# A transformer block on one core: the input of 13 of 16 batches is loaded transposed and normalised in that layout, under a new instruction order

## The diff under test

For batches 3 to 15 (0-based), the host also gives x transposed, and the kernel loads it into the space of the no longer needed raw weights. The per-token scale and shift of the layernorm are stored to DRAM as two rows and loaded back broadcast to all partitions. GpSimd multiplies the transposed x by the scale row, VectorE adds the shift row, and ScalarE modulates the result from SBUF. The transposes `t1` and the normalisations `norm1` of these batches are gone. The order of all engines and the use of the banks are new, with the round now beginning at the output projection. In rounds 10 and 11 a projection still lies between the two halves of a product with masked scores.

```diff
-BANKS = {0: [("WO", -2), ("KV1", 1), ("T1", 3)],
-         1: [("TQ0", 1), ("F2", -8)],
...
+BANKS = {0: [("KV0", 0), ("T4", -7), ("V", 1)],
+         1: [("WO", -3), ("SS", -2), ("QK0", 1)],
+         2: [("TQ0", 0), ("T1", 2), ("F2", -9)],
+         3: [("TQ1", 0), ("QK1", 1)],
+         4: [("T5", -9), ("KV1", 0), ("SC0", 0)],
+         5: [("F1", -8), ("SC1", 0)],
+         6: [("O0", -1), ("SC2", 0)],
+         7: [("O1", -1), ("SC3", 0)]}
...
+NTE = 3
+def loaded_transposed(b):
+    return NTE <= b < NB
...
+        after_wqkv = wqkv[:].rearrange("p k n -> p (k n)")
+        xT = [after_wqkv[:, p * NT * E:(p + 1) * NT * E].rearrange("p (k t) -> p k t", k=NH) for p in range(2)]
+        rows = [after_wqkv[:, 2 * NT * E:3 * NT * E], wo_in[:].rearrange("p k n -> p (k n)")]
...
+            def load_transposed(b):
...
+                sp.dma_start(xT[b % 2], a["xT"][b]).then_inc(S[f"xT_loaded{b % 2}"], 16)
+
+            def store_rows(b):
...
+                sp.wait_ge(S["nmr1_done"], b + 1)
+                sp.dma_start(rows_dram[b].rearrange("(k t p) -> p k t", k=2, t=NT), both1[b % 2][:], allow_slow_non_contiguous=True).then_inc(S[f"rows_stored{b % 2}"], 16)
+
+            def load_rows(b):
...
+                sp.wait_ge(S[f"rows_stored{b % 2}"], 16 * ((b - NTE) // 2 + 1))
...
+                sp.dma_start(rows[b % 2], rows_dram[b].partition_broadcast(P)).then_inc(S[f"rows_loaded{b % 2}"], 16)
...
             for i in range(2, 12):
-                spread_values(i)
-                load(i + 8)
-                attention_gate(i - 1)
-                experts_gate(i - 7)
-                store(i - 10)
+                spread_values(i - 1)
+                load(i + 7)
+                store_rows(i + 3)
+                attention_gate(i - 2)
+                load_rows(i + 2)
+                store(i - 11)
+                experts_gate(i - 8)
+                load_transposed(i + 3)
...
             def t1(b):
-                if not on(b):
+                if not 0 <= b < NTE:
...
             for i in range(2, 12):
+                out_proj(i - 3)
+                lora_b(i - 10)
+                t5(i - 9)
+                f1(i - 8)
+                t2(i)
+                inter(i - 1)
+                kv(i)
+                sum_squares(i - 2)
+                pv(i - 1, 0)
+
+                if i in (10, 11):
+                    project(i + 1, 0)
+                    pv(i - 1, 1)
+                else:
+                    pv(i - 1, 1)
+                    project(i + 1, 0)
+                t4(i - 7)
+                project(i + 1, 1)
+                base(i - 9)
                 scores(i)
                 values(i + 1)
-                t4(i - 7)
-                lora_b(i - 9)
-                out_proj(i - 2)
-                t5(i - 8)
-                f1(i - 7)
-                t2(i + 1)
-                inter(i)
-                kv(i + 1)
-                sum_squares(i - 1)
-                pv(i, 0)
-
-                if i in (10, 11):
-                    project(i + 2, 0)
-                    pv(i, 1)
-                else:
-                    pv(i, 1)
-                    project(i + 2, 0)
-                t1(i + 3)
-                base(i - 8)
-                project(i + 2, 1)
...
             def norm1(b):
-                normalise(b, xn, rstd1, nmr1, "nmr1_done", "t1_ps", "xn_done")
+                if 0 <= b < NTE:
+                    normalise(b, xn, rstd1, nmr1, "nmr1_done", "t1_ps", "xn_done")
...
-                modulate("T1", hT[b % 2], b, SA, CA).then_inc(S["hT_done"], 1)
+                src = bank("T1") if b < NTE else xn[b % 2][:].rearrange("p k t -> p (k t)")
+                modulate(src, hT[b % 2], b, SA, CA).then_inc(S["hT_done"], 1)
...
+            def scale_rows(b):
+
+                if not loaded_transposed(b):
+                    return
+                p = b % 2
+                n = (b - NTE) // 2 + 1
+                pool.wait_ge(S[f"xT_loaded{p}"], 16 * n)
+                pool.wait_ge(S[f"rows_loaded{p}"], 16 * n)
+                pool.wait_ge(S["hT_done"], b - 1)
+                pool.tensor_tensor(xn[p][:], xT[p], rows[p][:, 0:NT * P].unsqueeze(1).broadcast_to([P, NH, NT * P]),
+                                   ALU.mult).then_inc(S["rows_scaled"], 1)
...
+            def add_rows(b):
+                if not loaded_transposed(b):
+                    return
+                p = b % 2
+                dve.wait_ge(S["rows_scaled"], b - NTE + 1)
+                dve.tensor_tensor(xn[p][:], xn[p][:], rows[p][:, NT * P:].unsqueeze(1).broadcast_to([P, NH, NT * P]),
+                                  ALU.add).then_inc(S["rows_added"], 1)
```

More of the change, by code:

```diff
@@ L77, in previous_use @@
             i -= 1
-        if on(i + order[n][1]):
+        if on(i + order[n][1]) and not (order[n][0] == "T1" and i + order[n][1] >= NTE):
             return order[n][0], i + order[n][1]
@@ L133, in build @@
         ve1, ve2 = two("ve1_", [P, NT]), two("ve2_", [P, NT])
-        rstd1, rstd2 = two("rstd1_", [P, NT]), two("rstd2_", [P, NT])
-        nmr1, nmr2 = two("nmr1_", [P, NT]), two("nmr2_", [P, NT])
+        both1 = two("both1_", [P, 2, NT])
+        rstd1, rstd2 = [t[:, 0] for t in both1], two("rstd2_", [P, NT])
+        nmr1, nmr2 = [t[:, 1] for t in both1], two("nmr2_", [P, NT])
+        after_wqkv = wqkv[:].rearrange("p k n -> p (k n)")
+        xT = [after_wqkv[:, p * NT * E:(p + 1) * NT * E].rearrange("p (k t) -> p k t", k=NH) for p in range(2)]
+        rows = [after_wqkv[:, 2 * NT * E:3 * NT * E], wo_in[:].rearrange("p k n -> p (k n)")]
         neg1, neg2 = two("neg1_", [P, NT]), two("neg2_", [P, NT])
@@ L290, in store_gates @@
                 sp.wait_ge(S["gates_stored"], 16)
+            load_transposed(3)
+            load_transposed(4)
+            store_rows(3)
+            load_rows(3)
             store_gates()
@@ L294, in _ @@
             load(8)
-            spread_values(1)
-            load(9)
-            attention_gate(0)
+            store_rows(4)
             for i in range(2, 12):
-                spread_values(i)
-                load(i + 8)
-                attention_gate(i - 1)
-                experts_gate(i - 7)
-                store(i - 10)
-            store(2)
-            experts_gate(5)
[L308 to L313, removed]
+                spread_values(i - 1)
[6 more added lines that the diff above has]
+                load_transposed(i + 3)
+            load_rows(14)
+            store(1)
+            spread_values(11)
+            store_rows(15)
+            load_rows(15)
+            load_transposed(15)
+            attention_gate(10)
+            store(2)
+            spread_values(12)
+            experts_gate(4)
+            store(3)
+            attention_gate(11)
+            attention_gate(12)
+            spread_values(13)
+            store(4)
+            experts_gate(5)
+            attention_gate(13)
             spread_values(14)
-            attention_gate(13)
             experts_gate(6)
+            spread_values(15)
             experts_gate(7)
+            attention_gate(14)
             store(5)
-            spread_values(15)
             experts_gate(8)
-            attention_gate(14)
+            store(6)
             attention_gate(15)
-            store(6)
             experts_gate(9)
@@ L616, in _ @@
             gates()
+            t1(1)
+            project(0, 1)
             project(0, 0)
-            project(0, 1)
-            t1(1)
+            values(0)
             second_shifts()
-            values(0)
+            t2(0)
             second_scales()
-            t2(0)
+            kv(0)
             project(1, 0)
+            scores(0)
+            project(1, 1)
+            t1(2)
             values(1)
[L626 to L629, removed]
@@ L670, in _ @@
-                t1(i + 3)
-                base(i - 8)
-                project(i + 2, 1)
+            lora_b(2)
+            out_proj(9)
+            t5(3)
+            f1(4)
+            t2(12)
+            inter(11)
+            kv(12)
+            sum_squares(10)
+            pv(11, 0)
+            pv(11, 1)
+            project(13, 0)
+            base(3)
+            project(13, 1)
             lora_b(3)
+            t4(5)
             scores(12)
-            t4(5)
+            out_proj(10)
@@ L704, in _ @@
             project(15, 0)
+            t4(7)
             project(15, 1)
-            out_proj(12)
+            scores(14)
             base(5)
-            scores(14)
-            t4(7)
             values(15)
-            lora_b(5)
             f1(7)
             t5(6)
-            t2(15)
             inter(14)
-            kv(15)
-            sum_squares(13)
+            lora_b(5)
+            out_proj(12)
             pv(14, 0)
             pv(14, 1)
+            sum_squares(13)
+            t2(15)
+            kv(15)
+            out_proj(13)
+            scores(15)
+            t4(8)
             base(6)
-            t4(8)
-            scores(15)
-            out_proj(13)
```

(277 more changed lines are left out.)

317 lines of the change are left out of this document (143 added, 174 removed), and 1 row of the table S.

## The computation

```python
mod = (silu(c) @ wmod).reshape(16, 6, 1, -1)
sa, ca, ga, sb, cb, gb = (mod[:, i] for i in range(6))      # ga, gb kept at least 0.25 in size
h = layernorm(x) * (1 + ca) + sa
q, k, v = rotary(h @ Wq), rotary(h @ Wk), h @ Wv            # 16 heads of 16 dims
attn = lightning_attn(q, k, v, slopes)                      # linear attention with decay, in chunks
x = x + ga * (rms_norm(attn, rms_w) @ Wo)
h = layernorm(x) * (1 + cb) + sb
base = h @ weight.T
w = top 2 of softmax(h @ router_w.T), made to sum to 1      # 8 experts
experts = sum over e of w[e] * (h @ lora_A[e].T) @ lora_B[e].T * 2
x = x + gb * (base + experts)
```

## Where the time went without the edit

| what | value |
| --- | --- |
| median of 3 executions | 261.56 us (261.05 to 261.82) |
| the profiled execution | 261.58 us |
| its span | 259.8 us |
| TensorE busy | 246.5 us (95%) |
| VectorE busy | 202.7 us (78%) |
| ScalarE busy | 195.2 us (75%) |
| GpSimd busy | 178.9 us (69%) |
| chain that ended last | TensorE 90%, VectorE 3%, DMA 2%, issue 2%, ScalarE 2% |

### Its profile

One profiled execution on the slowest core, in us unless ns is written; L12 is line 12 of the kernel. 1 busy time (PEld: TensorE's weight loads), 2 busy tenths in 40 slices (PEclk: granted clock), 3 DMA queues, 4 the chain that ended last, 5 costly groups with the idle time before them and its releaser, 6 DMA issues.

```text
span 259.8 us, 11466 instructions
## 1 busy us (share of the span) xinstructions
PE 246.5 (95%) x4392; PEld 218.8 (84%) x4392; DVE 202.7 (78%) x679; ACT 195.2 (75%) x482; POOL 178.9 (69%) x235
## 2 busy tenths in 40 slices
PE   0999898999999999999999999999999999999994
PEld 0678687879898898989898989898999989999883
DVE  2588885978788797989697887866878779898683
ACT  2549987878888899999787887769778594684730
POOL 3189573759577796969495967758195648888873
PEclk9999999999999999999999999999999999999999
DMA  6990423031230313202020120214131031222342
GB/s 227 381 314 9 115 73 82 30 98 33 77 90 17 103 33 97 64 26 63 3 62 25 41 84 3 75 50 140 30 85 44 4 102 54 71 88 80 110 134 83
DMA packets 25381, 21.43 MB, mean 82 GB/s; under 512 B 2528, under 2 KB 24160, under 8 KB 25328
## 3 DMA queue, kind: packets, MB, share of 16 engines
q1 hardware_dynamic: 24768, 19.99, 25.9%
q10 hardware_dynamic: 560, 0.72, 0.9%
HBM read 12.28 MB, written 4.23 MB: 64 GB/s over the span
## 4 chain that ended last, share of the span: by engine, by line
PE 90%; DVE 3%; DMA 2%; issue 2%; ACT 2%; POOL 0%; SPq 0%; DVEq 0%; ACTq 0%; POOLq 0%
PE ps L347 56%; PE ps L350 22%; PE ps L449 5%; PE ps L407 3%; PE ps L562 3%; DMA X<-in_x 2%; PE ps L528 1%; DVE up L1603 1%; DVE pT L1464 0%; ACT q_m L908 0%; ACT xn L810 0%; DVE stat L1374 0%; DVE X L1876 0%; POOL rstd L1139 0%; ACT vk L893 0%
## 5 line engine op out<-in xcount | busy, mean ns | idle before, releaser
L1157 POOL TENSOR_TENSOR qk<-rotc,rots 128x256 f32<-128x256 f32 x32 | 23.9, 751 | 39.0 <-DVE rots L1419 39.0
L347 PE MATMUL ps<-wqkv_hi,hThi 128*128 128x512 f32 (+1 forms) x128 | 47.4, 370 | 0.1
L347 PE MATMUL ps<-wqkv_hi,hTlo 128*128 128x512 f32 (+1 forms) x128 | 43.3, 338 | 0.0
L347 PE MATMUL ps<-wqkv_lo,hThi 128*128 128x512 f32 (+1 forms) x128 | 43.3, 338 | 0.0
L1464 DVE TENSOR_TENSOR pT<-ps,dmask 128x1024 f32<-128x1024 f32 x32 | 37.7, 1220 | 6.6 <-PE ps L347 6.6
L1139 POOL TENSOR_TENSOR rstd<-ve,half 128x2 f32<-128x2 f32 x32 | 23.4, 730 | 8.8 <-ACT neg L793 6.7
L347 PEld LDWEIGHTS ps<-wqkv_hi,hThi 128*128 128x128 f32 x128 | 24.2, 189 | 5.9 <-issue 2.3
L1416 DVE TENSOR_TENSOR rotc<-ps,small 128x256 f32<-128x256 f32 x32 | 13.5, 422 | 17.6 <-PE ps L347 17.4
L347 PEld LDWEIGHTS ps<-wqkv_hi,hTlo 128*128 128x128 f32 x128 | 24.1, 188 | 2.9
L1220 POOL TENSOR_TENSOR X<-X,up 128x512 f32<-128x512 f32 x15 | 19.3, 1287 | 9.5 <-DVE up L1603 9.5
L347 PEld LDWEIGHTS ps<-wqkv_lo,hThi 128*128 128x128 f32 x128 | 24.3, 190 | 1.6
(11 more groups left out here) (115 smaller groups left out, 783.0 us busy)
## 6 DMA issues: line engine op xcount, KB each, us to landing
X<-in_x SPq DMA_DIRECT2D x16, 256.0 KB, 4.5
vx<-v SPq DMA_DIRECT2D x64, 64.0 KB, 2.1
out<-X SPq DMA_DIRECT2D x15, 256.0 KB, 2.5
gate_a<-gates_dram SPq DMA_DIRECT2D x16, 128.0 KB, 3.7
gate_b<-gates_dram SPq DMA_DIRECT2D x16, 128.0 KB, 3.4
wmod<-in_wmod SPq DMA_DIRECT2D x2, 512.0 KB, 6.8
wqkv<-in_wqkv SPq DMA_DIRECT2D x1, 768.0 KB, 7.3
wmod<-in_wmod ACTq DMA_DIRECT2D x1, 512.0 KB, 4.0
```

The costliest lines, as they stand in the source:

```text
L347: return pe.matmul(out, lhsT, rhs, start=start, stop=stop)
L1157: pool.tensor_tensor(qk[t][b % 2][:, :, :, 0:8].rearrange("p w h d -> p (w h) d"), rotc[t][:], rots[t][:], ALU.add).then_inc(S[f"rotadd{t} ...
```

## A guess before measuring

The prediction took TensorE, busy 79.96 of 80 us, to bound the kernel. From 261.6 us it took 5.9 us for removed transposes and added 0.9 us of new waits, giving 256.6 us, between 253.0 and 261.0.

## Measured

The changed kernel takes 327.81 us, median of 4 executions (323.29 to 332.44), against 261.33 us (261.05 to 261.82) for the kernel before on the same chip. The profiled execution took 323.29 us, with a span of 321.3 us.

What follows compares the result with a forecast made beforehand.

Steps and rivals of the forecast that it cites:

- 5.9 us of transposes saved: On TensorE: removing the first transposes of 13 batches saves 0.45 us a batch, 5.9 us in all, all on the path.
- 0.9 us of new waits: Across all engines: the new order can win or lose a wait here and there; 0.9 us was allowed for new waits.
- should hide: Transfers of x transposed and the two rows, out and back broadcast: ordered about a round ahead, so no time added.
- The prices of the added work: Per batch: a 128x512 product on GpSimd at about 1.28 us and a 128x512 sum on VectorE at about 0.69 us.
- they fit: Added work over 80 us: 9 us on GpSimd (to 69), 4.8 us on VectorE (to 68.5), fitting with less slack.
- The rival that was named: Each batch's new chain comes late for its projection; TensorE waits 0.65 us in 13 batches, about 264 us; chance of slower 0.11.

## Review

### Why the prediction was wrong

The prediction had 256.6 us, from 5.9 us of transposes saved and 0.9 us of new waits. Measured were 327.8 us, the other way and far outside the range of 253 to 261.

**Main cause.** Each of the 13 stores of the layernorm's two rows writes 512 single words from 128 partitions to 512 neighbouring addresses in DRAM, and takes 9 to 12 us to land. These stores alone make all or nearly all of the loss. The proof is on both sides: with only these stores added, the kernel before went from 261.6 to 327.2 us (316.6 in the fastest execution), and with the same 512 words per store written 512 B apart it took 260.65 us. In the changed kernel, stores of 128 pieces of 16 B brought 327.8 down to 269.1 us. The loss itself is TensorE's: its idle time goes up by 45.5 us, and its busy time, at a clock that drops to half level in and after idle stretches, by 16.0 us, with 52 matmuls fewer.

**How the stores reach TensorE is known in part.** Some transfers are late (with the stores alone, the attention gate's load took 11.9 us instead of 3.7 and x 6.7 instead of 4.5; the spread values kept their 2.1). But only 5.3 us of TensorE's idle time in the changed kernel were put down to a late transfer of data that the kernel before doesn't wait for, and 3.3 us of that stayed with 16 B pieces. Most of it, 32.7 us, and 30.5 us with the stores alone, stands before matmuls that wait for no semaphore. Seven of these gaps, over both kernels, contain the start of a 16 KB packet of instructions, and TensorE goes on 2.3 to 2.6 us later. So late instructions are the likely path for them; for the other gaps, and for why the packets start late, the cause stays open, and no run separates it.

**The transfers "should hide" because they are issued a round ahead: this step failed.** It asked when the rows would be needed, and not what the store does to the rest of the kernel while it is under way; for that its sum had no term, and by the stores alone it was 66 us (55 by the fastest execution). TensorE hardly waited for the rows; it stood still in the middle of matmul groups. The form of the store was in the diff (one word per piece, a permitted slow access), 2 KB were counted and the pieces were not looked at. The Trainium skill, DMA: Bandwidth & Descriptors, Rules for kernel authors, says that a strided or non-contiguous last dimension becomes one descriptor per element, and to rearrange it. The trace agrees on the pieces (packets under 512 B went from 2528 to 9808), and the pieces of 16 B helped; but the number alone costs nothing here, as the words 512 B apart show. What makes neighbouring words slow on the path to DRAM wasn't found out.

**5.9 us for the 13 batches' transposes on TensorE: right in kind, a little high.** With the 16 B pieces, where the clock was 0.994 on the mean, TensorE was busy 242.9 us instead of 246.5, 3.6 us less; adding 0.6% of 266.7 us for the clock makes 5.2 us as an estimate.

**The prices of the added work were right, "they fit" was not.** Per batch a product on GpSimd and a sum on VectorE were to lie in the slack of these engines. The product took 1.285 us on GpSimd (1.28 forecast), and 12 of the 13 sums 0.68 us or, once, 1.10 us on VectorE (0.69 forecast). The sum of batch 14 took 6.93 us, as GpSimd ran without a gap beside it, and TensorE then waited 3.3 us for VectorE's next steps. With 16 B pieces, where both read the rows with a step and took 1.57 and mostly 1.08 us, leaving them out took the time from 269.1 to 263.9 us. So 26 operations said to lie in the slack cost 5.2 us in that slower form; in their own form this wasn't measured.

**0.9 us of new waits: mis-sized by a factor of ten.** With the store's fault mended by 16 B pieces, TensorE's idle time was 23.8 us against 13.3, 10.5 us more: 3.3 us for the first spread values, which SyncE issues behind the first load of rows, and that had to wait 6.0 us for GpSimd to be through with the output weights; and a row of waits of 1 to 2 us. Issuing the spread values first only moved the wait (272.3 us). That is more than the transposes gave, so 256.6 us wasn't reached in any form: 269.1 us with 16 B pieces, 275.7 us with one stretch of 2 KB of other values a store. The room in busy shares over 80 us said nothing about single points at which an engine with a fixed order waits.

**The rival that was named** had 264 us, from every batch's rows coming 0.65 us late for its projection. The side was right, the mechanism wasn't: the main loss did not come from the rows being late but from what their stores did to the rest, and the new waits were several times the 8.4 us that it allowed (45.5 us more idle time).

### What to carry to other kernels

Look at a small DMA by its pieces and their addresses, not by its bytes: stores of 512 single words side by side in DRAM took 9 to 12 us to land here and cost about 5 us each (65.6 us over 13, an estimate), and the same words 512 B apart cost nothing. When transfers are late and an engine waits before instructions that have nothing to wait for, look at the transfers that were added; adding only the suspect one to the kernel before is the shortest proof, and the start times of the instruction packets show whether instructions come late. A layout change that takes a few us off the bounding engine pays only if its chain adds no wait at any fixed point of the other engines' orders.

### What the runs showed of the hardware

- Single words to neighbouring DRAM addresses: 13 stores of 512 words cost 65.6 us by the medians (261.6 to 327.2 us; 55 us by the fastest execution), at 512 B from one another nothing (260.65 us), with 3.4 us to landing. The packets' own recorded time, 9 ns each, shows nothing of it.
- TensorE can stand still before a matmul that waits for no semaphore. In seven such gaps of 2.8 to 6.2 us a 16 KB packet of the instruction queue started only within the gap, and TensorE went on 2.3 to 2.6 us after the start; in the kernel before, the 35 packets started while it was running, but for one in a gap of 0.3 us.
- A VectorE sum of two SBUF operands, 0.68 us in most other places, took 6.93 and 8.14 us beside GpSimd operations without a gap between them, and ended 0.5 to 0.6 us after the last of these. The Trainium skill, GPSIMD Engine Reference, Specifications, says that GpSimd shares its SBUF interfaces with VectorE and that instructions with two SBUF inputs contend; the traces agree with it, and in both the wait lasted over five or six GpSimd operations, though no run moved these away.
- Reading one operand with a step of 16 B made the 128x512 product 1.57 instead of 1.285 us on GpSimd, and the sum mostly 1.08 instead of 0.68 us on VectorE. With the slower form the sum of batch 14 took 1.33 us, not 6.93, beside other GpSimd operations.
